# One VectorE outer product more, weighing ahead of the fourth score tile, projection over six steps, key stores by GpSimd

### Which function is being tuned?

```python
def _L0_xattn_ref(x, state, ...):                 # recurrent layer
    ...
    def step(s, rkvw):
        r_t, k_t, v_t, w_t = rkvw
        a = k_t[:, :, :, None] * v_t[:, :, None, :]        # outer product
        out = jnp.einsum('bhk,bhkd->bhd', r_t, u * a + s)
        return (a + w_t[:, :, :, None] * s, out)
    _, outs = jax.lax.scan(step, s0, xs)
    ...

def _gqa_forward(hidden_state, encoder_hidden_state, encoder_attention_mask, ...):
    q = hidden_state @ Wq + bq
    k = encoder_hidden_state @ Wk + bk                     # projection of the context
    v = encoder_hidden_state @ Wv + bv
    ...
    scores = jnp.einsum('bkgld,bksd->bkgls', q, k) * scale
    scores = scores + encoder_attention_mask[:, :, None, :, :]
    attn = jax.nn.softmax(scores, axis=-1)
    out = jnp.einsum('bkgls,bksd->bkgld', attn, v)         # weighing
    ...
```

### Which lines change?

Both outer products of a group go to VectorE, one right after the other. In a step of the attention, TensorE weighs the step before between the third and the fourth score tile, no longer behind the fourth; what was put in behind the weighing moves with it. The six TensorE products of the key and value projection, two in each of steps 1, 2 and 3 of half 0, go one to each of steps 6 to 11; the plan of the maxima follows (in half 0 four per step in steps 6 to 11 and two in the others). The six stores of the key parts go from SyncE to GpSimd, each part right after it is made, and GpSimd splits keys after the second maxima of the sequence. On SyncE the load of the queries and that of the keys come apart, with the negated maxima between. Reads of the shared bank `ps_m` wait on new predecessors accordingly.

```diff
@@ GpSimd, recurrent layer @@
                         nc.gpsimd.tensor_copy(aa[:, c, :, :, 0], state[:, c]).then_inc(S["state_set"], 1)
-                    if s is not None:
-                        pool.wait_ge(S["xh2_ready"], s * 4 + 4)
-                    outer(pool, nc.gpsimd, f, 1)
@@ VectorE, recurrent layer @@
                 if s is not None:
                     outer(dve, nc.vector, s, 0)
+                    outer(dve, nc.vector, s, 1)
@@ attention, plan @@
-        KV_STEPS, V_STEPS = (1, 2, 3), (9, 10)
-        MAX_STEP, ROWS_STEP, CHANNELS_STEP, PROJECT_STEP = 4, 5, 7, 8
+        KV_STEPS, V_STEPS = (6, 7, 8, 9, 10, 11), (9, 10)
+        MAX_STEP, ROWS_STEP, CHANNELS_STEP, PROJECT_STEP = (5, 4), 1, 3, 4
-        TAIL_STEPS = (5, 8, 11)
+        TAIL_STEPS = ((0, 2, 5), (5, 8, 11))
         def maxima_behind(j, s):
-            if j == 0 and s in KV_STEPS:
-                return (0, 1, 3)
-            if j == 0 and s % 4:
-                return (0, 3)
+            if j == 0:
+                return (0, 1, 2, 3) if s in KV_STEPS else (0, 1)
             return (0, 1, 3) if s % 2 else (0, 1, 2)
+        WEIGH_BEHIND = 2
@@ SyncE @@
-                if not is_at(b, B - 1, B - 2):
-                    need(S["kparts_ready"], b + 3)
-                    store_keys(b + 2)
-                    need(S["b_done"], 2 * UNITS * b + UNITS)
-                    load_stack(b + 2, par, 0)
                 if not is_at(b, 0):
                     need(S["y_ready"], b)
                     sp.dma_start(out[b - 1], y_out[:, :]).then_inc(S["out_done"], 16)
+                if not is_at(b, B - 1, B - 2):
+                    need(S["b_done"], 2 * UNITS * b + UNITS)
+                    load_queries(b + 2, par, 0)
                 if not is_at(b, B - 1):
                     load_negmax(2 * b + 2, 1 - par, 0)
+                if not is_at(b, B - 1, B - 2):
+                    load_keys(b + 2, par, 0)
@@ GpSimd, attention @@
+            def store_keys(b, *which):
+                for blk, part in enumerate(K_PART):
+                    if part in which:
+                        pool.dma_start(k_blocks[b, :, blk], kp[:, part, :]).then_inc(S["k_out"], 16)
             def k_parts(b, par):
+                src, rest = kvt[par][0:KV * HEAD, :], kr[:, :]
                 pool.wait_ge(S["kv_act"], 3 * b + 3)
-                parts(pool, nc.gpsimd, kp, kvt[par][0:KV * HEAD, :], kr[:, :], "kparts", b + 1)
+                nc.gpsimd.tensor_copy(kp[:, 0, :], src).then_inc(S["kparts_high"], 1)
+                pool.wait_ge(S["kparts_high"], b + 1)
+                nc.gpsimd.tensor_tensor(rest, src, kp[:, 0, :], ALU.subtract).then_inc(S["kparts_rest"], 1)
+                store_keys(b, 0)
+                pool.wait_ge(S["kparts_rest"], b + 1)
+                nc.gpsimd.tensor_copy(kp[:, 1, :], rest).then_inc(S["kparts_mid"], 1)
+                pool.wait_ge(S["kparts_mid"], b + 1)
+                nc.gpsimd.tensor_tensor(kp[:, 2, :], rest, kp[:, 1, :], ALU.subtract).then_inc(S["kparts_ready"], 1)
+                store_keys(b, 1)
+                pool.wait_ge(S["kparts_ready"], b + 1)
+                store_keys(b, 2)
             def body(b, par):
                 max_parts(2 * b + 1)
+                if not is_at(b, 0):
+                    rsqrt(b - 1)
+                    normalise(b - 1)
                 if not is_at(b, B - 1, B - 2):
-                    keys_stored(b + 1)
                     pool.wait_ge(S["kv_done"], 3 * b + 9)
                     if not is_at(b, B - 3):
                         load_ctx(pool, b + 3)
-                    k_parts(b + 2, par)
-                if not is_at(b, 0):
-                    rsqrt(b - 1)
-                    normalise(b - 1)
                 if not is_at(b, B - 1):
                     max_parts(2 * b + 2)
+                if not is_at(b, B - 1, B - 2):
+                    keys_stored(b + 1)
+                    k_parts(b + 2, par)
@@ TensorE, half @@
                 for s in range(NS):
                     for k in range(HK):
                         scores_b(i, par, n, s, k, masked)
                         if k in maxima_behind(j, s):
                             step_a()
-                        if s == 0 and k == 1 and not (j == 0 and is_at(b, 0)):
-                            weigh(n - 1, par if j else 1 - par, 1 - j, NS - 1)
-                    if s in TAIL_STEPS:
-                        step_a()
-                    if s >= 1:
-                        if s == 1:
-                            wait(pe, S["o_act"], n)
-                        weigh(n, par, j, s - 1)
-                    if j == 0 and s in KV_STEPS:
-                        chunk = s - KV_STEPS[0]
-                        for c in range(CH):
-                            if more2:
-                                keys_values(b + 2, chunk, c, ps_m, ...)
-                            step_a()
-                    ...
+                        if k == WEIGH_BEHIND:
+                            if s in TAIL_STEPS[j]:
+                                step_a()
+                            if s >= 1:
+                                if s == 1:
+                                    wait(pe, S["o_act"], n)
+                                weigh(n, par, j, s - 1)
+                            elif not first:
+                                weigh(n - 1, par if j else 1 - par, 1 - j, NS - 1)
+                            beside_weighing(b, par, j, s, n, more, more2, first)
+            def beside_weighing(b, par, j, s, n, more, more2, first):
+                if j == 0 and s in KV_STEPS and more2:
+                    chunk, c = divmod(s - KV_STEPS[0], CH)
+                    keys_values(b + 2, chunk, c, ps_m, ...)
+                ...
```

More of the change, by code:

```diff
@@ L930, in plan_of_maxima @@
             todo = [[(2 * p + a, t, chunk) for a in range(2) for t in range(TILES) for chunk in range(3)] for p in range(2)]
-            sides = [1 - UNIT_HEADS[k] // 2 for s in range(NS) for k in maxima_behind(j, s)]
-            kv_sides = [1] * (len(todo[1]) - sides.count(1)) + [0] * (len(todo[0]) - sides.count(0))
-            assert len(sides) + len(kv_sides) == STEPA - 3 and len(kv_sides) == (CH * len(KV_STEPS) if j == 0 else 0)
             plan, until = [], []
             for s in range(NS):
-                plan += [todo[1 - UNIT_HEADS[k] // 2].pop(0) for k in maxima_behind(j, s)]
-                if s in TAIL_STEPS:
-                    plan.append((None, TILES, TAIL_STEPS.index(s)))
-                if j == 0 and s in KV_STEPS:
-                    plan += [todo[kv_sides.pop(0)].pop(0) for _ in range(CH)]
+                for k in range(HK):
+                    if k in maxima_behind(j, s):
+                        plan.append(todo[1 - UNIT_HEADS[k] // 2].pop(0))
+                    if k == WEIGH_BEHIND and s in TAIL_STEPS[j]:
+                        plan.append((None, TILES, TAIL_STEPS[j].index(s)))
                 until.append(len(plan))
             return plan, until
+        WEIGH_BEHIND = 2
         PLAN_A, UNTIL_A = zip(*[plan_of_maxima(j) for j in range(2)])
@@ L947, in step_after @@
         def step_after(j, s):
-            return UNTIL_A[j][s] + 1
+            return UNTIL_A[j][s]
         block = ctx.enter_context(nc.Block())
@@ L998, in need, with load_queries @@
                 sp.sem_inc(S["turn"], 1)
[L1000 to L1005, removed]
+            def load_queries(b, par, j):
                 i = slot(par, j, 0)
@@ L1017, in load_stack, with load_keys @@
                           .then_inc(S[f"kst_in{i}"], 16)
+            def load_keys(b, par, j):
+                i = slot(par, j, 0)
                 need(S["k_out"], K_OUT * (b + 1))
@@ L1022, in load_stack @@
                     sp.dma_start(kst[i][to, :, 0:S2], src).then_inc(S[f"kst_in{i}"], 16)
+            def load_stack(b, par, j):
+                load_queries(b, par, j)
+                load_keys(b, par, j)
             def load_negmax(m, par, j):
@@ L1049, in _ @@
             sp.wait_ge(S["dve_set"], KST01_SET)
-            sp.wait_ge(S["kparts_ready"], 1)
             sp.wait_ge(S["pool_set"], MASK_SET)
-            store_keys(0)
             load_stack(0, 0, 0)
@@ L1059, in _ @@
             load_mask3(0, 0)
-            sp.wait_ge(S["kparts_ready"], 2)
-            store_keys(1)
             load_stack(1, 1, 0)
@@ L1136, in _ @@
             load_ctx(pool, 1)
+            pool.wait_ge(S["kparts_ready"], 1)
+            store_keys(0, 0, 1, 2)
             mask_parts(0)
@@ L1355, in step_a @@
                     step += 1
+                first = j == 0 and is_at(b, 0)
                 for s in range(NS):
@@ L1361, in half @@
                             step_a()
-                        if s == 0 and k == 1 and not (j == 0 and is_at(b, 0)):
-                            weigh(n - 1, par if j else 1 - par, 1 - j, NS - 1)
-                    if s in TAIL_STEPS:
-                        step_a()
-                    if s >= 1:
-                        if s == 1:
```

(33 more changed lines are left out.)

### What did one profiled run look like?

The page is one execution under the profiler, slowest core; times in us unless marked ns, Lnnn a source line. Parts: engine busy times, 40 slices in busy tenths (PEclk is TensorE's granted clock), DMA queues, the critical chain, the costliest instruction groups (busy, mean ns, idle before and its releaser), DMA issues.

```text
span 2843.4 us, 46126 instructions
## 1 busy us (share of the span) xinstructions
PE 2309.0 (81%) x15361; PEld 760.1 (27%) x15361; DVE 2123.1 (75%) x3450; ACT 1648.0 (58%) x3843; POOL 991.7 (35%) x940
## 2 busy tenths in 40 slices
PE   5677777755398888888888888888888888888887
PEld 2333334333122222222222222222222222222221
DVE  2888898884587777777777777777777777777760
ACT  3233323321037777677777767777777677777774
POOL 2522332320524333343443333434333343443301
PEclk8788888876579999999999999999999999999995
DMA  6355565443533333333333333333333333333200
GB/s 209 96 105 113 100 100 115 66 69 54 125 129 103 112 97 105 103 118 96 112 107 112 96 107 108 109 103 110 113 100 104 103 119 95 113 105 114 67 25 5
DMA packets 171285, 287.12 MB, mean 101 GB/s; under 512 B 83477, under 2 KB 110087, under 8 KB 168871
## 3 DMA queue, kind: packets, MB, share of 16 engines
q1 hardware_dynamic: 152224, 195.57, 28.3%
q0 software_dynamic: 12800, 65.81, 7.1%
q10 hardware_dynamic: 6022, 22.78, 2.5%
HBM read 200.03 MB, written 84.07 MB: 100 GB/s over the span
## 4 chain that ended last, share of the span: by engine, by line
PE 53%; ACT 13%; issue 4%; DVE 3%; DMA 0%; ACTq 0%; SPq 0%; POOL 0%; POOLq 0%; DVEq 0%
PE ps_o L1303 21%; PE ps_b L1289 15%; ACT probs L1484 13%; PE ps_m L1206 6%; PE ps_a L1241 4%; DVE mx L1521 2%; PE ps_a L1234 2%; PE ps_m L1261 1%; PE ps_m L1273 1%; PE ps_m L1217 1%; PE ps_m L1268 1%; PE ps_m L1253 0%; DVE kst L1505 0%; DMA k_blocks<-kp 0%; DVE kp L978 0%
## 5 line engine op out<-in xcount | busy, mean ns | idle before, releaser
L1521 DVE TENSOR_REDUCE mx<-ps_a 128x1 f32<-128x482 f32 (+1 forms) x2496 | 1511.8, 652 | 452.0 <-PE ps_a L1241 443.2
L1484 ACT ACTIVATE probs<-ps_b 128x400 f32<-128x400 f32 (+1 forms) x3072 | 1305.4, 510 | 302.4 <-PE ps_b L1289 299.5
L1289 PE MATMUL ps_b<-qst,kst 51*128 51x400 bf16 x3072 | 783.4, 339 | 231.3 <-ACT probs L1484 212.1
L1241 PE MATMUL ps_a<-kst,qst 48*128 48x482 bf16 (+1 forms) x2304 | 718.9, 377 | 20.7 <-DMA kst<-k_blocks 13.6
L1303 PE MATMUL ps_o<-probs,v 128*9 128x400 f32 x6144 | 669.7, 509 | 0.0
L1289 PEld LDWEIGHTS ps_b<-qst,kst 51*128 51x128 bf16 x3072 | 219.1, 94 | 883.8 <-ACT probs L1484 779.9
L1241 PEld LDWEIGHTS ps_a<-kst,qst 48*128 48x128 bf16 x2304 | 177.5, 94 | 213.1 <-DVE mx L1521 162.6
L301 POOL TENSOR_TENSOR x<-x,xn 128x400 f32<-128x400 f32 x80 | 94.3, 1206 | 293.0 <-DVE x L711 293.0
L1206 PE MATMUL ps_m<-ctx_t,wkv 128*128 128x482 f32 x360 | 194.1, 621 | 0.0
L978 POOL CAST max<-rowmax 128x13 bf16<-128x13 f32 x64 | 12.7, 198 | 511.1 <-DVE rowmax L1528 511.1
L1428 ACT ACTIVATE kvt<-ps_m,bkv 128x482 f32<-128x482 f32 (+1 forms) x90 | 59.6, 662 | 216.6 <-PE ps_m L1206 216.6
(11 more groups left out here) (166 smaller groups left out, 2317.2 us busy)
## 6 DMA issues: line engine op xcount, KB each, us to landing
ctx_t<-in_ctx_t POOLq DMA_DIRECT2D x32, 1444.0 KB, 8.0
k_blocks<-kp SPq DMA_DIRECT2D x192, 180.5 KB
kst<-k_blocks SPq DMA_DIRECT2D x128, 270.8 KB
mask<-mp_dram SPq DMA_DIRECT2D x96, 287.7 KB
mp_dram<-mp SPq DMA_DIRECT2D x32, 846.1 KB
vb<-v_dram SPq DMA_DIRECT2D x128, 200.0 KB, 4.5
ctx_t<-in_mask ACTq DMA_DIRECT2D x25, 722.0 KB, 6.1
mask<-in_mask POOLq DMA_DIRECT2D x32, 564.1 KB, 4.9
```

The costliest lines, as they stand in the source:

```text
L1241: mm = nc.tensor.matmul(dst, qst[i][rows, u % 2, t * P:(t + 1) * P], kst[i][rows, u % 2, s0:s0 + n], start=True, stop=not masked, skip_gro ...
L1289: mm = nc.tensor.matmul(dst[:, 0:QC], kst[i][side, u % 2, keys], qst[i][side, u % 2, :], start=True, stop=not masked, skip_group_check=True)
L1484: nc.scalar.activation(probs[s % 2][0:rows, u, :], ps_b[0:rows, (HK * s + k) % RING, 0:QC], ACT.Exp)\
L1521: nc.vector.tensor_reduce(mx[j][:, tile, chunk:chunk + 1], ps_a[:, step % RING, 0:n], AX, ALU.max)\
```

### How long did it take before?

| what | value |
|---|---|
| time, median of 3 runs (lowest to highest) | 2835.65 us (2827.94 to 2846.97) |
| profiled execution: its own time / its span | 2845.25 us / 2843.4 us |
| busy over the span: TensorE, VectorE, ScalarE, GpSimd | 81%, 75%, 58%, 35% |
| recurrent layer, 90 to 640 us: TensorE, VectorE, GpSimd busy; granted clock | 388.53, 475.90, 162.95 of 550 us; 0.81 |
| attention, 1400 to 1600 us: TensorE, VectorE, ScalarE busy; granted clock | 176.29, 154.32, 142.26 of 200 us; 1.00 |
| chain of waits that ended last: TensorE, ScalarE, VectorE | 53%, 13%, 3% |

### What happened to the run time?

Run time went down by 2.8%.

| | before | after |
|---|---|---|
| time, median of 4 runs (lowest to highest) | 2841.2 us (2827.94 to 2846.97) | 2760.44 us (2758.24 to 2762.75) |
| ratio, 95% interval | | 0.9722 (0.9683 to 0.9762) |
| span of the profiled execution | 2843.4 us | 2756.4 us |

The account below looks back on a forecast made before the run. The prediction took VectorE to set the pace in the recurrent layer and TensorE to be nearest to full in the attention. Its sum was 2836 - 36 (recurrent layer) - 130 (attention) = 2670 us, range 2600 to 2750.

Parts of the forecast that it names:

- The recurrent layer: Recurrent layer: VectorE no longer held up by GpSimd's outer product; 6 us less per turn in six turns, about 36 us.
- The attention: Attention step: weighing before the fourth score tile fills TensorE's wait; 4.2 of 7.2 us per sequence, 31 sequences, about 130 us.
- the sum: Whole kernel: 2836 - 36 - 130 = 2670 us, with 4.2 us per sequence in the attention.
- The leftover waits: Attention: the rest of the 7.2 us stays in steps where projection and weighing together outlast three queued exponentials.
- The key stores on GpSimd: Attention: stacked keys 6 us late in 30 sequences lose 180 us, about 2850 us; slower by over 1%: 0.06.

### Why was the prediction half right?

The forecast was 2670 us with 2600 to 2750; the time was 2760 us. Faster was right, the size was not. Of the 87 us between the two traced executions the recurrent layer gave 34.5 (36 forecast), the stretch from there to the first score tile 9.3 (nothing forecast), the attention up to the 31st sequence 23 (130 forecast), and the last sequence 20.3 (nothing forecast).

**The recurrent layer: right in its mechanism, a little less in size.** The forecast was 36 us less, 6 us in each of six turns, because VectorE no longer stands behind GpSimd's outer product. In five turns one of the two `xi` instructions (VectorE, two inputs in SBUF) took 7.18 to 7.19 us beside a GpSimd product of 8.57 to 8.59 us, and each time it ended 0.43 us after that product; after, all 16 took 0.63 to 0.64 us. From the first of them to the next mix, which waits for what TensorE makes of them, those five turns took 16.9 us on average and take 11.18 us now: 5.7 us per turn in five turns, some 29 us. The last scan came 34.5 us earlier in the profiled execution, and about 30 us over all traces; with this part of the change alone the kernel took 2816 us instead of 2838. The Trainium skill (SBUF — State Buffer, Who interferes with whom) has VectorE and GpSimd share a pair of ports under an exclusive lock, and a VectorE instruction with two SBUF inputs contend with a GpSimd instruction that reads SBUF. The trace agrees: 7.19 us against 0.63 us for the same instruction.

**The attention: wrong.** 130 us, 4.2 us per sequence, were forecast on this step: weighing in front of the fourth score tile fills TensorE's wait there and needs nothing later than the third tile already needed. A sequence went from 62.77 to 62.01 us, 0.8 us less. The second half of the step is where it broke. The score tiles share a ring of three banks, so the third tile needs the exponential of the tile three before it, and with the weighing moved that is the first tile behind the weighing. The wait of 0.39 us in front of the fourth tile became one of about 0.2 us in front of the third, in nearly every step, and the plain step, one without other work, went from 2.03 to 1.98 us. A step is a chain: the weighing (0.79 us), the first tile behind it and its exponential (0.93 us), the tile that takes its bank, up to the next weighing (0.27 to 0.30 us). With exponentials of half the columns, 0.17 us shorter, the plain step fell by 0.16 to 0.17 us, which shows the chain. With the weighing, and the work that stands behind it, put back behind the fourth tile and everything else as changed, the kernel took 2758 us: as the diff made it, the move was worth nothing.

**The main cause of the missing gain** is what moved with the weighing. The projection, the output rows, the values and the rest stand directly behind it, before the first tile, so they lengthen the chain instead of running inside it. In projection steps the second ring, of maxima tiles for VectorE, is held up in the same way, with VectorE idle 0.88 us, and ends last: with the shorter exponentials such a step stayed at 3.23 us. With this work one score tile later and nothing else different, the kernel took 2614 us instead of 2760, and a sequence 57.06 us instead of 62.01. The counter-test in the kernel before: the weighing moved alone gave 2741 us and 59.96 us per sequence, and with that work moved along 2877 us and 63.77 us. So 5.7 us per sequence (62.77 to 57.06) were there to be had, more than the 4.2 of the sum, but not by filling the wait of a plain step, which takes 1.98 to 2.00 us in that kernel too. 4.95 us of them hang on the place of the other work alone; the diff's place for it gave these away, and the prediction did not follow such a step through the ring.

**The leftover waits: misplaced.** The prediction left waits only to steps where projection and weighing outlast three queued exponentials. They came in nearly all steps: TensorE waited 523 times for an exponential in 1400 us, some 23 times in a sequence of 24 steps; before, it was 22 times.

**The spread of the projection and the new plan of the maxima** were given no term. With the weighing behind the fourth tile, the kernel with all the rest of the change takes 61.86 us per sequence and the kernel before 62.77: 0.9 us for them together with the key stores and the new place of the first weighing of each half. None of these was tried alone.

**The key stores on GpSimd: a risk that did not come.** The prediction feared stacked keys that come 6 us late. In the middle of the attention no wait of TensorE is put down to the stacked keys. At the start the stretch from the last scan to the first score tile is 166.1 to 167.8 us in all kernels with the stores on GpSimd and 174.8 to 175.9 us in all with the stores on SyncE: 8 us that the sum lacked. The traces show where most of them come from. Before, VectorE split the first keys while GpSimd split the mask, and three of VectorE's instructions took 3.04, 3.40 and 2.73 us. After, GpSimd issues the stores first, so its split of the mask comes later, and the same three took 1.65, 0.90 and 1.65 us, 5.0 us less; the other traces of each kind have these times within 0.01 us. It looks like the collision of the recurrent layer once more; the stores were not moved alone.

**The end: 20 us that the sum lacked too.** The last sequence and what follows took 67.4 us instead of 87.7, because TensorE's granted clock stayed at full until the last weighing. Whether the change brings this is open. The kernel with the outer product alone has the attention of before and takes 71 us there in its traced execution, the fastest of four; the changed kernel and its variants with whole exponentials take 64.9 to 67.4 us. The forecast was lucky in these two stretches: without their 30 us it would have been some 120 us off, not 90.

### What carries over to other kernels?

In a loop over a ring of buffers, write down the chain from the long instruction over the first buffer filled behind it, through the consumer, to the buffer's reuse, and compare it with the step before counting an idle gap as gain; moving the long instruction among the fillers moves the gap along. Work that has no place of its own belongs behind the first fill, where it covers the consumer's latency, not between the long instruction and that fill. A part of a change that moves along with another deserves its own run: one line's place was worth 146 us here.

### What did the runs show of the hardware?

The busy time of TensorE was no measure of its work here. The same matmuls of one sequence count 55.3 us before (176.29 of 200 us at 62.77 us each), 57.0 us after (183.83 at 62.01) and 55.3 us with the other work behind the fourth tile (193.66 at 57.06). With the half exponentials a delayed tile even shows no gap: two tiles read as one piece of 0.72 us. So the distance from weighing to weighing is what was compared here. The Trainium skill (Trainium Kernel Development and Optimization, Performance Expectations) calls matmul busy time a bad metric for how close a kernel is to roofline, the limit of the hardware, because matmuls are pipelined. The traces agree: at 92% busy, one moved call still made the sequences 8% shorter.

TensorE's clock in the last sequence, from the busy times by stretch (length, PE, PEld, DVE, ACT and POOL busy, then the granted clock), first of the kernel before, then of the one with the outer product alone, then of the one after:

```profile
2730.00:2755.00 25.00, 21.71 (x191) 6.44 (x193) 20.96 (x38) 20.42 (x51) 1.94 (x6) 1.00 0.02 6
2755.00:2780.00 25.00, 22.42 (x117) 4.09 (x109) 1.85 (x5) 15.04 (x38) 0.82 (x4) 0.62 0.01 2
```

```profile
2730.00:2760.00 30.00, 24.06 (x171) 6.39 (x169) 1.58 (x5) 24.31 (x59) 4.56 (x8) 0.99 0.03 9
2760.00:2800.00 40.00, 24.07 (x140) 5.58 (x139) 2.13 (x7) 17.59 (x43) 3.46 (x5) 0.71 0.01 3
```

```profile
2720.00:2740.00 20.00, 15.84 (x120) 3.97 (x119) 0.21 (x1) 16.93 (x41) 0.00 (x0) 1.00 0.00 1
```

The last sequence has no maxima to make for another, and TensorE has pauses in every step. In the kernel before, the granted clock falls to 0.62 over the second stretch, a mixture of the 2.4 and the 1.2 GHz level, and most steps there take 3.0 us instead of 2.0. With the same attention and the outer product moved it holds to about 2760 us; after, to the last weighing. What decides when it falls was not tried.
